# Attention with a mixture of experts behind it: projections and value products moved into the head loop, fewer and other transfers ahead of it

### Which function is being tuned?

```python
# attention, target = layernorm(x), source = ctx, both masks the same
q = einsum('oc,bct->bot', Wq, target) + bq;  k = ... Wk, source;  v = ... Wv, source
q, k, v = (a.reshape(b, 16, 8, 256) for a in (q, k, v))
dot = einsum('bhdt,bhds->bhts', q, k) / sqrt(8)
mask = target_mask[:, :, :, None] * source_mask[:, :, None, :]
dot = mask * dot - (1.0 - mask) * 1000000.0
amap = softmax(dot, axis=-1) * mask
x = x + tanh(g_xattn) * einsum('bhts,bhds->bhdt', amap, v).reshape(b, 128, t)
# experts, on layernorm(x)
topk_w, topk_idx = top_k(softmax(h @ gate_w.T), 6)       # weights then normalized
routed = sum over the 6 of  w * (silu(h @ w1[e].T) @ w2[e].T)
x = x + tanh(g_ffn) * (routed + silu(g) * u @ shared_down.T)
```

### Which lines change?

Projections 2 and 3 and the first value product move from ahead of the loop into it: projections 2 to 7 at steps 2, 5, ..., 17, value products at steps 6, 9, 12, 15. Parts are laid out in DRAM without the split in halves, so that one transfer sends what two did (the weights' rows are permuted to fit). Mask rows go out once and are spread by the load into the stack, two transfers a stack in place of four, with no copy in DRAM. The sends of the maxima move from SP's queue to ScalarE's, two steps behind the transposition of the maxima. The gate scalars have a semaphore of their own, and their tanh is taken at step 20. The mask's arithmetic and the zeroing of `q_st[0]` move from VectorE to GpSimd, that of `k_st[0]` the other way. The loads of x and ctx for elements 2 to 7 wait for wq and the first part of ctx. SP sends parts 0 ahead of the mask, and parts 4 to 7 ahead of the shared expert's weights.

```diff
-        PARTS_OUT = (96, 64)
-        STACK_IN = 16 * 12
+        PARTS_OUT = (48, 32)
+        STACK_IN = 16 * 10
-        FULLS, VALUES = 4, 1
-        fulls_at = {2 + 4 * n: FULLS + n for n in range(B - FULLS)}
-        values_at = {4 + 4 * n: VALUES + n for n in range(4 - VALUES)}
+        FULLS = 2
+        fulls_at = {2 + 3 * n: FULLS + n for n in range(B - FULLS)}
+        values_at = {6 + 3 * n: n for n in range(4)}
+        TANH_AT = 20
...
             def send(t, at):
-                for half in range(2):
-                    dst = parts[2 * n:2 * n + 2, half, at, :, :].rearrange("b p t -> p b t")
-                    src = t[half * HALF:half * HALF + HALF, j % RB, :].bitcast(F32)
-                    eng.dma_start(dst, src.rearrange("p (b t) -> p b t", b=2)).then_inc(parts_out[j], 16)
+                eng.dma_start(parts[2 * n:2 * n + 2, at, :, :].rearrange("b p t -> p b t"),
+                              t[:, j % RB, :].bitcast(F32).rearrange("p (b t) -> p b t", b=2)).then_inc(parts_out[j], 16)
...
-                for u in range(2):
-                    sp.dma_start(q_lane(s, MASK_LANE, u, 4 * u, 4 * u + 4), rows_q).then_inc(use, 16)
-                    sp.dma_start(k_lane(s, MASK_LANE, 4 * u, 4 * u + 4), rows_k).then_inc(use, 16)
+                sp.dma_start(q_st[s][at, :, :].bitcast(F32), masks[0:4].to_broadcast([4, H, T])).then_inc(use, 16)
+                sp.dma_start(k_st[s][at, :, :].bitcast(F32), masks[4:8].to_broadcast([4, HP, T])).then_inc(use, 16)
...
+            send_parts(sp, 0)
             sp.wait_ge(aug, 4)
-            sp.dma_start(mask_small, mask_hl[:, :, :].bitcast(F32)).then_inc(aug_out, 16)
-            sp.wait_ge(aug_out, 16)
-            sp.dma_start(mask_rows.rearrange("b r h t -> (b r) h t"),
-                         mask_small.rearrange("b r (o t) -> (b r) o t", o=1).to_broadcast([8 * B, HP, T])).then_inc(aug_out, 16)
-            send_parts(sp, 0)
+            sp.dma_start(mask_rows, mask_hl[:, :, :].bitcast(F32)).then_inc(aug_out, 16)
+            sp.wait_ge(zeroed[0], 2)
+            load_k(0)
             load_masks(0)
             load_masks(1)
-            load_k(0)
             load_k(1)
             send_parts(sp, 2)
             send_parts(sp, 3)
             load_stacks(2)
+            for j in range(4, B):
+                send_parts(sp, j)
             sp.dma_start(sgu_sb[:, :, :, :, :], sgu).then_inc(ld_shared, 16)
             sp.dma_start(sd_sb[:, :, :], sd).then_inc(ld_shared, 16)
-            for j in range(FULLS, B):
-                send_parts(sp, j)
-            for b in range(B):
-                send_max(b)
-                if 1 <= b and b + 2 < B:
-                    load_stacks(b + 2)
+            for b in range(3, B):
+                load_stacks(b)
...
+            act.wait_ge(ld_ctx[0], 16)
+            act.wait_ge(ld_wq, 16)
             act.dma_start(x_sb[:, 2:B, :], x[:, 2:B, :]).then_inc(ld_x[1], 16)
             act.dma_start(ctx_sb[:, 2:B, :], ctx_in[:, 2:B, :]).then_inc(ld_ctx[1], 16)
...
+                if a == TANH_AT:
+                    act.wait_ge(ld_g, 32)
+                    act.activation(tg[:, 0:2], g_sb[:, :], ACT.Tanh).then_inc(tanh_g, 1)
+                for kind, b, c in events.get(a - 2, []):
+                    if kind == "max":
+                        send_max(b)
...
             pe.wait_ge(ld_ctx[0], 16)
-            pe.wait_ge(ld_w, 32)
+            pe.wait_ge(ld_wk, 16)
             project(0)
+            pe.wait_ge(ld_wq, 16)
+            project(1)
             pe.wait_ge(ident_done, 1)
             pe.wait_ge(ld_turn, 16)
             tr(bank[7][:, 0:B * TC], mask_r[:, :], ident[0:B * TC, 0:B * TC]).then_inc(mask_turned, 1)
-            project(1)
-            pe.wait_ge(ld_ctx[1], 16)
-            for j in range(2, FULLS):
-                project(j)
-            pe.wait_ge(ld_wv, 64)
-            for j in range(VALUES):
-                project_values(j)
-            pe.wait_ge(consts, 9)
```

More of the change, by code:

```diff
@@ L32, in build_gated_block @@
     HP = H // 2
-    HALF = P // 2
     LANES = 8
@@ L48, in sem @@
             return es.enter_context(nc.semaphore(name))
[L51 to L54, removed]
+        q_parts = nc.dram_tensor("q_parts", [B, 2, P, T], F32).ap()
+        k_parts = nc.dram_tensor("k_parts", [B, 3, P, T], F32).ap()
+        mask_rows = nc.dram_tensor("mask_rows", [B, 8, T], F32).ap()
         slots = nc.dram_tensor("slots", [E * CAP + P, RW], F32).ap()
@@ L166, in build_gated_block @@
                 score[1][:, 512:1024], b6[:, :], b7[:, :]]
-        ld_w, ld_wv, ld_small, ld_mask, ld_turn, ld_gate, ld_shared = [sem(n) for n in (
-            "ld_w", "ld_wv", "ld_small", "ld_mask", "ld_turn", "ld_gate", "ld_shared")]
+        ld_wk, ld_wq, ld_wv, ld_g, ld_small, ld_mask, ld_turn, ld_gate, ld_shared = [sem(n) for n in (
+            "ld_wk", "ld_wq", "ld_wv", "ld_g", "ld_small", "ld_mask", "ld_turn", "ld_gate", "ld_shared")]
         ld_x, ld_ctx, ld_bc = [[sem(f"{n}{i}") for i in range(2)] for n in ("ld_x", "ld_ctx", "ld_bc")]
@@ L357, in build_gated_block, with q_lane, k_lane @@
         flat_mask = mask.rearrange("(o b) t -> o (b t)", o=1)
-        def q_lane(s, lane, u, lo=0, hi=2 * D):
+        def q_lane(s, lane, u):
             heads = q_st[s][:, :, :].bitcast(F32).rearrange("p h t -> p (h t)")
-            return heads[LANES * lo + lane:LANES * hi:LANES, u * HP * T:(u + 1) * HP * T]
-        def k_lane(s, lane, lo=0, hi=2 * D):
-            return k_st[s][:, :, :].bitcast(F32).rearrange("p h t -> p (h t)")[LANES * lo + lane:LANES * hi:LANES, :]
+            return heads[lane:P:LANES, u * HP * T:(u + 1) * HP * T]
+        def k_lane(s, lane):
+            return k_st[s][:, :, :].bitcast(F32).rearrange("p h t -> p (h t)")[lane:P:LANES, :]
         def send_parts(eng, j):
@@ L383, in load_q @@
             eng.wait_ge(parts_out[b // 2 * 2 + 1], PARTS_OUT[1])
+            qp = q_parts[b].rearrange("l (d u h) t -> u (l d) (h t)", u=2, h=HP)
             for u in range(2):
-                qp = q_parts[b, u].rearrange("l (d h) t -> (l d) (h t)", h=HP)
                 for n in range(2):
-                    eng.dma_start(q_lane(b % 3, 2 * u + n, u), qp).then_inc(stack_in[b % 3], 16)
+                    eng.dma_start(q_lane(b % 3, 2 * u + n, u), qp[u]).then_inc(stack_in[b % 3], 16)
         @block.sync
@@ L391, in _ @@
             sp.dma_start(x_sb[:, 0:2, :], x[:, 0:2, :]).then_inc(ld_x[0], 16)
-            sp.dma_start(w_sb[:, 0, :], wk).then_inc(ld_w, 16)
+            sp.dma_start(w_sb[:, 0, :], wk).then_inc(ld_wk, 16)
             sp.dma_start(ctx_sb[:, 0:2, :], ctx_in[:, 0:2, :]).then_inc(ld_ctx[0], 16)
-            sp.dma_start(w_sb[:, 1, :], wq).then_inc(ld_w, 16)
+            sp.dma_start(w_sb[:, 1, :], wq).then_inc(ld_wq, 16)
             def load_masks(b):
@@ L399, in load_masks @@
                     sp.wait_ge(zeroed[b], 2)
-                sp.wait_ge(aug_out, 32)
-                rows_q = mask_rows[b, 0:4].rearrange("r h t -> r (h t)")
-                rows_k = mask_rows[b, 4:8].rearrange("r h t -> r (h t)")
-                for u in range(2):
-                    sp.dma_start(q_lane(s, MASK_LANE, u, 4 * u, 4 * u + 4), rows_q).then_inc(use, 16)
-                    sp.dma_start(k_lane(s, MASK_LANE, 4 * u, 4 * u + 4), rows_k).then_inc(use, 16)
+                    sp.wait_ge(aug_out, 16)
+                at = slice(MASK_LANE, MASK_LANE + 4 * LANES, LANES)
+                masks = mask_rows[b].rearrange("r (o t) -> r o t", o=1)
+                sp.dma_start(q_st[s][at, :, :].bitcast(F32), masks[0:4].to_broadcast([4, H, T])).then_inc(use, 16)
+                sp.dma_start(k_st[s][at, :, :].bitcast(F32), masks[4:8].to_broadcast([4, HP, T])).then_inc(use, 16)
             def load_k(b):
                 sp.wait_ge(parts_out[b // 2 * 2], PARTS_OUT[0])
+                kp = k_parts[b].rearrange("l (d u h) t -> u (l d) (h t)", u=2, h=HP)
                 for u in range(2):
-                    kp = k_parts[b, u].rearrange("l (d h) t -> (l d) (h t)", h=HP)
                     for n in range(2):
-                        sp.dma_start(k_lane(b % 3, 2 * u + n), kp[D * n:D * n + 2 * D]).then_inc(stack_in[b % 3], 16)
+                        sp.dma_start(k_lane(b % 3, 2 * u + n), kp[u, D * n:D * n + 2 * D]).then_inc(stack_in[b % 3], 16)
             def load_stacks(b):
@@ L419, in load_stacks @@
                 load_q(sp, b)
[L421 to L425, removed]
-            sp.wait_ge(aug, 4)
-            sp.dma_start(mask_small, mask_hl[:, :, :].bitcast(F32)).then_inc(aug_out, 16)
-            sp.wait_ge(aug_out, 16)
-            sp.dma_start(mask_rows.rearrange("b r h t -> (b r) h t"),
-                         mask_small.rearrange("b r (o t) -> (b r) o t", o=1).to_broadcast([8 * B, HP, T])).then_inc(aug_out, 16)
-            send_parts(sp, 0)
+            send_parts(sp, 0)
+            sp.wait_ge(aug, 4)
+            sp.dma_start(mask_rows, mask_hl[:, :, :].bitcast(F32)).then_inc(aug_out, 16)
```

(62 more changed lines are left out.)

### What did one profiled run look like?

One profiled execution on the slowest core, in us unless ns is written; L12 is line 12 of the kernel. 1 busy time (PEld: TensorE's weight loads), 2 busy tenths in 40 slices (PEclk: granted clock), 3 DMA queues, 4 the chain that ended last, 5 costly groups with the idle time before them and its releaser, 6 DMA issues.

```text
span 430.5 us, 8023 instructions
## 1 busy us (share of the span) xinstructions
PE 341.4 (79%) x2211; PEld 245.3 (57%) x2211; DVE 232.3 (54%) x659; ACT 175.3 (41%) x349; POOL 193.3 (45%) x255
## 2 busy tenths in 40 slices
PE   1413945959799999999967778999999999999345
PEld 0103624645556556554443357998988887888234
DVE  7611973747577887743435734444444444434166
ACT  4110103726355565555601002555545544545143
POOL 7821410001538678685886510454544444444300
PEclk9855976988989999999986899999999999999759
DMA  7698994564633515018312222999999999996296
GB/s 230 199 220 233 288 338 134 174 172 135 204 92 133 160 44 174 31 56 244 128 64 77 79 67 72 278 290 296 309 287 293 296 274 269 281 263 197 68 420 215
DMA packets 48029, 83.79 MB, mean 195 GB/s; under 512 B 8967, under 2 KB 35312, under 8 KB 46840
## 3 DMA queue, kind: packets, MB, share of 16 engines
q1 hardware_dynamic: 31520, 57.08, 46.3%
q10 hardware_dynamic: 10912, 13.19, 9.8%
q0 software_dynamic: 5568, 13.16, 9.3%
HBM read 54.85 MB, written 31.17 MB: 200 GB/s over the span
## 4 chain that ended last, share of the span: by engine, by line
PE 43%; DMA 21%; DVE 13%; SPq 12%; issue 4%; POOL 2%; ACTq 2%; ACT 1%; DVEq 1%; POOLq 0%
DMA rows<-slots 9%; PE score L1309 8%; PE b L1217 5%; SPq L373 5%; PE b L1183 5%; DVE mx L939 5%; PE score L1201 5%; PE score L1318 4%; PE b L1318 4%; DMA y<-routed 3%; PE b L1299 3%; PE b L1145 3%; SPq L412 2%; DMA routed<-y_sb,s_idx 2%; SPq L387 2%
## 5 line engine op out<-in xcount | busy, mean ns | idle before, releaser
L625 POOL DMA_INDIRECT routed<-y_sb,s_idx x66 | 64.2, 973 | 82.8 <-ACT y_sb L768 60.2
L939 DVE TENSOR_REDUCE mx<-b 128x2 f32<-128x512 f32 x128 | 82.5, 682 | 31.4 <-PE b L1183 31.3
L743 ACT ACTIVATE probs<-score 128x1024 f32<-128x1024 f32 x64 | 65.3, 1025 | 70.5 <-PE score L1201 70.1
L1309 PE MATMUL score<-xe,w_sb 128*88 128x128 f32 x528 | 68.7, 273 | 1.2 <-ACT xe L755 1.2
L1183 PE MATMUL b<-k_st,q_st 126*128 126x256 f32 x256 | 60.6, 337 | 10.9 <-DMA q_st<-q_parts 7.1
L1309 PEld LDWEIGHTS score<-xe,w_sb 128*88 128x88 f32 x528 | 63.8, 156 | 7.2 <-issue 1.6
L1048 DVE SCALAR_TENSOR_TENSOR hs<-th,score 88x256 f32<-88x256 f32 x66 | 27.5, 417 | 68.6 <-ACT th L762 66.1
L1183 PEld LDWEIGHTS b<-k_st,q_st 126*128 126x128 f32 x256 | 41.6, 202 | 32.4 <-DVE mx L939 18.3
L592 POOL DMA_INDIRECT slots<-xn,slot_u x48 | 47.9, 998 | 25.4 <-issue 13.7
L1201 PE MATMUL score<-q_st,k_st 128*128 128x512 f32 x128 | 43.8, 427 | 8.8 <-DMA q_st<-nm 8.8
L762 ACT ACTIVATE th<-score 88x256 f32<-88x256 f32 x66 | 25.1, 380 | 31.9 <-PE score L1309 31.9
(11 more groups left out here) (164 smaller groups left out, 427.3 us busy)
## 6 DMA issues: line engine op xcount, KB each, us to landing
w_sb<-in_w_a SPq DMA_DIRECT2D x66, 324.0 KB, 4.9
rows<-slots SPq DMA_DIRECT2D x66, 134.0 KB, 6.2
slots<-prod ACTq DMA_DIRECT2D x16, 536.0 KB, 4.4
y<-routed SPq DMA_DIRECT2D x8, 768.0 KB, 9.3
k_st<-k_parts SPq DMA_DIRECT2D x32, 128.0 KB
q_st<-q_parts SPq DMA_DIRECT2D x24, 128.0 KB
w_sb<-in_w_b SPq DMA_DIRECT2D x66, 44.0 KB, 6.6
k_parts<-high SPq DMA_DIRECT2D x16, 128.0 KB, 5.5
```

What stands on the lines that cost most here:

```text
L625: pool.indirect_dma_start(out=routed, out_offset=bass.IndirectOffsetOnAxis(ap=s_idx[:, e.r:e.r + 1], axis=0), in_=y_sb[:, e.r % 4, :], in_ ...
L743: act.activation(probs[:, p % 4, 0:1024], score[p % 2][:, :], ACT.Exp, scale=1.0 / ROOT).then_inc(exp_done, 1)
L939: dve.tensor_reduce(mx[:, b % 2, :, h % 2 * HP + h // 2], bank[a_bank[a]].rearrange("p (c s) -> p c s", c=TC), AX.X, ALU.max).then_inc(max ...
L1309: last = mm(bank[3 + e.r % 2][0:IC, c * P:(c + 1) * P], w1_sb[:, e.r % WR, k, c * IC:(c + 1) * IC], xe[:, e.r % 2, k, :], start=(k == 0), ...
```

### How long did it take before?

| what | us |
|---|---|
| time, median of three | 430.76 |
| time of the profiled execution | 432.2 |
| its span | 430.5 |
| TensorE busy | 341.4 |
| VectorE busy | 232.3 |
| ScalarE busy | 175.3 |
| GpSimd busy | 193.3 |
| idle of TensorE before the first value product, for the gate scalars | 16.2 |
| idle of TensorE before the first second score, for the maxima | 8.8 |
| idle of TensorE before stacks, two times together | 7.1 |
| first step of the loop | 40.64 |

### Did it help?

Change in run time: -4.2%.

The kernel after takes 412.62 us (median of four, 409.65 to 416.35), the kernel before 431.16 us in the same comparison; the ratio is 0.9575, with a 95% interval of 0.9496 to 0.9654. The ratios here are of undisturbed executions only, so they are not the quotients of the medians. The two profiled spans are 430.5 and 410.4 us.

What follows compares the result with a forecast made beforehand. It took the loop's steady part as bound by TensorE and VectorE together, its late first third by transfers and queue order. Sum: 430.8 - 14 + 2.5 - 8 - 2.5 + 0.5 = 409 us, range 402 to 418.

Steps and rivals of the forecast that it cites:

- The start: Start of the attention loop: waiting only for the first stack, it comes at about 26.5 us instead of 40.64, minus 14 us.
- the 18.5 forecast: Loading of stack 0 ahead of the loop: its q lanes begin to be issued at 18.5 us, against 21.82 before.
- the 25.3 that the sum gave without crowding: Loop start: 18.5 us first issue, plus 2.7 for issuing four q lanes, plus 4.1 for landing, gives 25.3 us.
- the 1.2 us that I had added for crowding: Loop start: crowded transfers move it from 25.3 to about 26.5 us.
- The maxima: First exponent score: its 8.8 us wait for the maxima falls to 1 us when sent from ACT's queue, minus 8 us.
- The two stack waits: Waits for later stacks, 7.1 us in all, shrink as twelve transfers of some 0.6 us become ten: minus 2.5 us.
- The added work: First steps of the loop: two more projections and one more value product, on VectorE and TensorE, add 2.5 us.
- The exponentials: ACT's queue: issuing the maxima there delays some exponentials, plus 0.5 us.

### Why was the prediction right, and where it was off?

The forecast of 409 us, in a range of 402 to 418, met 412.6 us measured. The main cause of the outcome is that TensorE waits less for transfers in the first 100 us, because the work ahead of the loop is inside it and the queues issue fewer transfers in another order: TensorE began the attention loop 10.7 us earlier (29.91 in place of 40.64 us), and the waits that followed, 8.8 us for the maxima and 7.1 us for two stacks, fell to 3.8 and 1.1 us. By the first expert placement the kernel after is 20.5 us ahead, and that lead reaches the end almost whole (20.1 us).

- **The start, forecast at 14 us, gave 10.7.** This is the term that was mis-sized. The first issue of stack 0's q lanes was even earlier (17.38) than the 18.5 forecast. But I took 4.12 us for the landing of stack 0's last q load, from a load at 90.55 us in the loop, and it took 10.60: beside it stack 1, the mask broadcast and the value weights were loaded. With these held back until stack 0 had landed, the loop started at 24.82 us, close to the 25.3 that the sum gave without crowding. Against the 1.2 us that I had added for crowding stand 6.5 us of longer landing, and 5.1 us won by holding the others back. (The sum also counted 0.6 us twice: the 4.12 us run from the start of the last of four issues, and all four stood in it with 2.7 us.) Nor are all of the 10.7 us won by the change: the first projection began at 9.09 us in the trace of before and at 6.36 in that of after, and in four kernels with the loads of before it began at 6.66 to 7.63.
- **The maxima, forecast at 8 us, gave 7.3** at the first wait (8.79 to 1.50 us), and lost 2.3 again at a second one, where the send took 6.4 us to land, counted from the start of the second one's issue. With the maxima moved to ACT's queue alone, the wait fell to 2.09 us. The Trainium skill, "DMA: Bandwidth & Descriptors", section "Issuing engines are not separate DMA queues", says that transfers of all issuing engines interleave on the same 16 engines and that another issuer only saves the sequencer's time to initiate, usually small beside the transfer. The first half fits these traces: the landing of the first maxima on ACT's queue still varied from 3.7 to 6.9 us between kernels that differ in what SP's queue sends. The second doesn't hold here: what was saved was the place in SP's order, 9.2 us from the maxima being ready (57.35) to their first issue (66.54) behind sends of parts, against 2.2 us of landing.
- **The two stack waits, forecast at 2.5 us, gave 6.0, of which 2.3 were lost at the second maxima.** I counted only the ten transfers in place of twelve that load a stack. At stack 4 that is what happened. The issue of its first transfer, from a queue that stood idle until the stack's place was free, and TensorE's wait for it, before and then after:

```profile
102.97 0.62 SPq L404 DMA_DIRECT2D q_st<-mask_rows  x1
...
115.80 0.50 PE L1183 MATMUL b<-k_st,q_st 126*128 126x256 f32 x2 [2.76 <-DMA q_st<-q_parts]
```

```profile
85.70 0.67 SPq L400 DMA_DIRECT2D q_st<-mask_rows  x1
...
96.84 0.51 PE L1171 MATMUL b<-k_st,q_st 126*128 126x256 f32 x2 [1.07 <-DMA q_st<-q_parts]
```

The stack was whole 12.83 us after its place was free before, 11.14 after, and TensorE needed it after 10.07 us in both: 1.7 us. At stack 3 the wait of 4.32 us went to none, and there TensorE needed it 8.8 us after its place was free before, but 12.6 us after, mostly because it had waited 2.34 us for the second maxima in between (and its first value products behind that wait took 1.94 us, at the lower clock). If stack 3 too came 11.1 us after its place was free (an estimate from stack 4), some 2 us of the 4.32 are from the ten transfers and the rest is that other wait in its stead. Missing from the sum was what the earlier start puts at risk: with the parts of the kernel after sent in halves again, nothing else changed, SP's queue had no gap, the loads of stack 3 were issued 3.2 us late and TensorE waited 7.38 us for it; the placement came 6.85 us later.
- **The added work, forecast at 2.5 us, cost 3.3** (28.75 less 8.79 against 24.77 less 1.50).
- **The terms were added as if independent, and they are not.** With the work moved into the loop alone, in the kernel before, the time was 1.4% longer (ratio 1.0143): the start came 5.8 us earlier, but the sends of projections 2 and 3 shifted later in SP's queue and the maxima behind them waited 16.4 us. With the maxima alone it was 0.9% shorter (its interval just reaches no change), with both 1.4% shorter. Whole sends on top of both brought 2.0 us at the placement and nothing that shows in the time (ratio 0.9907 against 0.9859, intervals overlapping), though taking them out of the full change cost 6.85 us in the trace. The sum of separate terms fits only the change with all its parts.
- **The clock, in no term of the sum, helped.** Between the first second score and the first placement TensorE does the same 351 matmuls in both kernels. It was busy with them for 47.64 us before and 45.33 after, at a mean granted clock of 0.87 and 0.93. The plainest piece is the last one, from the end of the wait for stack 4 to the placement. In the windows view (us, then busy time and instructions of each engine, granted clock, share of the transfer engines, GB/s), before and then after:

```profile
115.80:124.58 8.78, 8.78 (x61) 5.11 (x61) 5.85 (x12) 5.09 (x7) 0.92 (x2) 0.81 0.20 66
```

```profile
96.84:104.10 7.26, 7.26 (x61) 4.56 (x61) 5.86 (x12) 5.09 (x7) 0.92 (x2) 1.00 0.24 80
```

The same 61 matmuls run without a gap in both and take 8.78 and 7.26 us. Behind the wait of 2.76 us a part of the stretch went at the lower level, 1.2 GHz, and a group of 16 value products took 1.94 us against 1.07 at the full clock; behind the wait of 1.07 us the clock stayed at 1.00. Of the 5.77 us between the first second score and the placement, the waits explain 3.67 net, and these 2.3 us of busy time cover the 2.1 left. That it was the shorter waits that kept the clock up is read from such stretches; no run isolated it. That the clock has these two levels and follows TensorE's activity agrees with the Trainium skill, "TensorE: Matmul & The Clock Gate", "Part 1: The HAM clock gate".
- **The exponentials, forecast at plus 0.5 us.** The stretch behind the first placement is 0.4 us longer; no run shows whether the sends of maxima on ACT's queue are the reason.

That the total came so close is partly luck. In the traces the gain was 20.1 us against 21.5 forecast: the start, the first maxima and the added work together fell 4.8 us short, and the stack waits net of the second maxima (1.2 us more than forecast) and the clock (2.1) made up for most of it.

What stays open: the start comes at 34.5 us with the loop, the maxima and whole sends, and at 29.9 in the full change. The trace of the former names the k lanes as last to land, and they stand behind eight mask-row transfers in SP's queue (issued from 24.29 us on, in place of 15.82). The held-back first loads and the mask arithmetic on GpSimd may have their share; they were not run apart. The cause of these 4.6 us is thus argued in part and not shown. The same holds at the placement: with the loop, the maxima and whole sends it comes at 114.86 us, 9.7 us ahead of the kernel before, and the full change is 10.8 us ahead of that. About half of the gain so needs the other parts (two mask-row transfers a stack, the order of the sends with the shared expert's weights behind them, the held-back loads, the moved mask work), and no run tells these apart.

### What carries over to other kernels?

Draw the issuing queue as a resource of its own: list in order what each queue issues, with its 0.6 us a transfer (up to 2.3 us at times in these traces), and look for what stands behind things it does not need. Large loads that are needed late are such things. Taking work out of the way moves what follows it onto the next limit, so do it together with the queue's order: alone, the earlier start made this kernel slower. For a landing time take a row from a stretch as crowded as the one in question. And a wait that vanishes may only have moved: see whether the engine still arrives at the same time.

### What did the runs show of the hardware?

- A load of 128 KB took 10.6 us to land while much else was moving, and stack 0, issued at the same time with those held back, was whole 5.1 us sooner.
- The time to issue is not constant: four sends of 128 KB from SP's queue took 2.59 us at 30 us in the kernel before and 4.13 us at 58 us, with the transfer engines fully busy both times (shares of 1.05 and 1.08), so the share alone doesn't tell it. What they moved differed, 203 and 341 GB/s.
- Two small transfers of maxima, issued at 53.8 and 53.7 us in two kernels that differ only in how parts are sent, landed 3.7 us after the start of the second one's issue with the sends in halves and 6.9 us with whole sends. In the second kernel 1.1 MB of weights were also issued up to 1 us ahead of them, in the first kernel 2 us behind them; which of the two cost the 3.2 us was not run apart. Between the full change and the same with sends in halves, both with the weights behind the maxima, the first maxima landed after 4.9 and 4.0 us, which points to the weights for the larger part.
